# A two-layer graph kernel on one core: its set-up reordered between VectorE, ScalarE and GpSimd

## What was changed

The two no-edge passes move ahead of the split of q, so that GpSimd's first parts run beside it; the adjacency tiles are loaded earlier for it. The three casts of the split become element-wise maxima of a value with itself. ScalarE loads the exponential's table with a small operation at the start, copies d out of PSUM beside hid, and sends q to DRAM after those copies. q's range is taken ahead of d's maximum. TensorE's restart (its first adjacency sums) no longer waits for the matmul with d's maximum, nor for low_d by a semaphore of its own; that matmul and the making of f go into the first pair, which VectorE runs ahead of its loop.

```diff
 SyncE
             for c in range(NX):
                 sp.dma_start(xT_all[...], xT[...]).then_inc(xT_in[c], 16)
+            for r in range(2):
+                sp.dma_start(adj_in[:, r, :], adjT[r * P:(r + 1) * P, :]).then_inc(adj_arrived[r], 16)
             sp.dma_start(ident_sb[:, :], ident).then_inc(later_in, 16)
             sp.dma_start(pick_in, pick).then_inc(later_in, 16)
-            for r in range(2):
-                sp.dma_start(adj_in[:, r, :], adjT[r * P:(r + 1) * P, :]).then_inc(adj_arrived[r], 16)
 TensorE
-            nc.tensor.matmul(ps[0:H, 7, 0:P], d_max[:, :], ident_sb[:, :], start=True, stop=True).then_inc(d_rows_mm, 1)
-            pe.wait_ge(zeroed, 6)
-            pe.wait_ge(d_diag_ready, 1)
-            nc.tensor.matmul(ps[:, 0, 0:H], ones[:, :], top_diag[:, :], start=True, stop=True).then_inc(d_top_mm, 1)
+            nc.tensor.matmul(ps[0:H, 1, 0:P], d_max[:, :], ident_sb[:, :], start=True, stop=True).then_inc(d_rows_mm, 1)
             pe.wait_ge(hid_ready, NT // HT)
+            pe.wait_ge(d_ready, NT // HT)
             pe.wait_ge(q_rows_in, 2 * 16)
-            pe.wait_ge(setup_ready, 1)
             pe.wait_ge(id_ready, 2)
+            def largest_d():
+                pe.wait_ge(zeroed, 6)
+                pe.wait_ge(d_diag_ready, 1)
+                nc.tensor.matmul(ps[:, 0, 0:H], ones[:, :], top_diag[:, :], start=True, stop=True).then_inc(d_top_mm, 1)
...
                     next_head(ib, q, h)
+                    if s == 1 and start and not previous:
+                        largest_d()
 ScalarE
+            act.wait_ge(zeroed, 4)
+            nc.scalar.activation(table_col[:, :], hx_tile[:, D:DV], ACT.Exp)
             act.wait_ge(heads_ready, 1)
...
-            act.wait_ge(q_summed, QC)
-            for c in range(4):
-                act.dma_start(q_dram[...], q_all[...]).then_inc(q_out, 16)
             for i in range(NT // HT):
                 act.wait_ge(hid_mm, i + 1)
                 nc.scalar.copy(hid[...], ps[...]).then_inc(hid_ready, 1)
+                nc.scalar.copy(d_all[...], ps[...]).then_inc(d_ready, 1)
...
-            act.wait_ge(f_exp_ready, 1)
-            nc.scalar.activation(f_all[:, :], f_all[:, :], ACT.Exp).then_inc(f_ready, 1)
+            act.wait_ge(q_summed, QC)
+            for c in range(4):
+                act.dma_start(q_dram[...], q_all[...]).then_inc(q_out, 16)
...
+                    if s == 2 and first:
+                        act.wait_ge(f_exp_ready, 1)
+                        nc.scalar.activation(f_all[:, :], f_all[:, :], ACT.Exp).then_inc(f_ready, 1)
 VectorE
+            no_edges(0, 0)
+            no_edges(0, 1)
             dve.wait_ge(q_summed, QC)
-            link(nc.vector.tensor_copy(q_parts[:, 0, :], q_all))
+            link(nc.vector.tensor_tensor(q_parts[:, 0, :], q_all, q_all, ALU.max))
             dve.sem_inc(q_split, 1)
             link(nc.vector.tensor_tensor(q_rest, q_all, q_parts[:, 0, :], ALU.subtract))
-            link(nc.vector.tensor_copy(q_parts[:, 1, :], q_rest))
+            link(nc.vector.tensor_tensor(q_parts[:, 1, :], q_rest, q_rest, ALU.max))
             dve.sem_inc(q_split, 1)
             link(nc.vector.tensor_tensor(q_rest, q_rest, q_parts[:, 1, :], ALU.subtract))
-            nc.vector.tensor_copy(q_parts[:, 2, :], q_rest).then_inc(q_split, 1)
-            no_edges(0, 0)
-            no_edges(0, 1)
-            for i in range(NT // HT):
-                dve.wait_ge(hid_mm, i + 1)
-                dve.wait_ge(hid_ready, i + 1)
-                nc.vector.tensor_copy(d_all[...], ps[...]).then_inc(d_ready, 1)
+            nc.vector.tensor_tensor(q_parts[:, 2, :], q_rest, q_rest, ALU.max).then_inc(q_split, 1)
+            tick(nc.vector.tensor_reduce(q_range[:, 0:1], q_all, AX.X, ALU.max))
+            link(nc.vector.tensor_reduce(q_range[:, 1:2], q_all, AX.X, ALU.min))
             dve.wait_ge(d_ready, NT // HT)
             nc.vector.tensor_reduce(d_max[...], d_all[...], AX.X, ALU.max).then_inc(d_max_ready, 1)
...
-            dve.sem_inc(setup_ready, 1)
             dve.wait_ge(d_rows_mm, 1)
-            link(nc.vector.tensor_reduce(d_top[:, :], ps[0:H, 7, 0:P], AX.X, ALU.max))
-            nc.vector.tensor_scalar(top_diag[:, :], ident_sb[0:H, 0:H], d_top[:, 0:1], None, ALU.mult).then_inc(d_diag_ready, 1)
-            dve.wait_ge(d_top_mm, 1)
-            link(nc.vector.tensor_tensor(heads(f_all[:, :]), heads(d_all[:, :]), each_tile(ps[:, 0, 0:H]), ALU.subtract))
-            nc.vector.tensor_tensor(heads(f_all[:, :]), heads(f_all[:, :]), each_tile(w_f[:, :]), ALU.mult).then_inc(f_exp_ready, 1)
-            tick(nc.vector.tensor_reduce(q_range[:, 0:1], q_all, AX.X, ALU.max))
-            link(nc.vector.tensor_reduce(q_range[:, 1:2], q_all, AX.X, ALU.min))
+            link(nc.vector.tensor_reduce(d_top[:, :], ps[0:H, 1, 0:P], AX.X, ALU.max))
+            nc.vector.tensor_tensor(top_diag[:, :], ident_sb[0:H, 0:H], d_top[:, 0:1].to_broadcast([H, H]), ALU.mult).then_inc(d_diag_ready, 1)
...
+                    if s == 3 and first:
+                        dve.wait_ge(d_top_mm, 1)
+                        link(nc.vector.tensor_tensor(heads(f_all[:, :]), heads(d_all[:, :]), each_tile(ps[:, 0, 0:H]), ALU.subtract))
+                        nc.vector.tensor_tensor(heads(f_all[:, :]), heads(f_all[:, :]), each_tile(w_f[:, :]), ALU.mult).then_inc(f_exp_ready, 1)
...
-            with dve.Fori(0, PAIRS // 2) as jj:
+            two_pairs(0, 0, True)
+            with dve.Fori(1, PAIRS // 2) as jj:
                 two_pairs(0, jj)
```

More of the change, by code:

```diff
@@ L143, in gnn_kernel @@
         eps_col = sb("eps_col", [P, 1])
+        table_col = sb("table_col", [P, 1])
         score_top = sb("score_top", [P, 2])
@@ L200, in gnn_kernel @@
         f_ready = sem("f_ready")
-        setup_ready = sem("setup_ready")
         h_tile_ready = sem("h_tile_ready")
@@ L686, in both_signs @@
                 nc.scalar.activation(vals[:, r, IB:2 * IB], vals[:, r, 0:IB], ACT.Abs, scale=1.0 / ALPHA).then_inc(abs_ready, 1)
-            act.wait_ge(q_summed, QC)
-            for c in range(4):
-                act.dma_start(q_dram[:, c * QC * HALF:(c + 1) * QC * HALF], q_all[c * HP + H:c * HP + 2 * H, :]).then_inc(q_out, 16)
             for i in range(NT // HT):
@@ L694, in _ @@
                                ps[:, i % 3 * 2:i % 3 * 2 + 2, :].rearrange("p b (t f) -> p b t f", t=2)[:, :, :, 0:F]).then_inc(hid_ready, 1)
+                nc.scalar.copy(d_all[:, i * HT * H:(i + 1) * HT * H].rearrange("p (b t h) -> p b t h", t=2, h=H),
+                               ps[:, i % 3 * 2:i % 3 * 2 + 2, :].rearrange("p b (t f) -> p b t f", t=2)[:, :, :, F:F + H]).then_inc(d_ready, 1)
                 if i == 2:
@@ L700, in _ @@
                     both_signs((i - 3) // 2, (i - 3) // 2)
-            act.wait_ge(f_exp_ready, 1)
-            nc.scalar.activation(f_all[:, :], f_all[:, :], ACT.Exp).then_inc(f_ready, 1)
+            act.wait_ge(q_summed, QC)
+            for c in range(4):
+                act.dma_start(q_dram[:, c * QC * HALF:(c + 1) * QC * HALF], q_all[c * HP + H:c * HP + 2 * H, :]).then_inc(q_out, 16)
             act.wait_ge(q_out, 4 * 16)
@@ L709, in leave, with pair @@
                     nc.scalar.copy(agg[:, g, bass.ds(ib * IB + b * HALF, HALF)], acc[:, g, b, :]).then_inc(agg_ready[g], 1)
-            def pair(ib, kp, r, previous=False):
+            def pair(ib, kp, r, previous=False, first=False):
                 for s in range(SLOTS):
@@ L725, in block_weights @@
                 kp = ib * PAIRS
-                pair(ib, kp, 0, previous)
+                pair(ib, kp, 0, previous, not previous)
                 pair(ib, kp + 1, 2)
@@ L916, in _ @@
             sign = [dve.snap(nc.vector.value_load(w_sign[0:1, h:h + 1], min_val=0, max_val=1) * IB) for h in range(H)]
+            no_edges(0, 0)
+            no_edges(0, 1)
             dve.wait_ge(q_summed, QC)
-            link(nc.vector.tensor_copy(q_parts[:, 0, :], q_all))
+            link(nc.vector.tensor_tensor(q_parts[:, 0, :], q_all, q_all, ALU.max))
             dve.sem_inc(q_split, 1)
             link(nc.vector.tensor_tensor(q_rest, q_all, q_parts[:, 0, :], ALU.subtract))
-            link(nc.vector.tensor_copy(q_parts[:, 1, :], q_rest))
+            link(nc.vector.tensor_tensor(q_parts[:, 1, :], q_rest, q_rest, ALU.max))
             dve.sem_inc(q_split, 1)
             link(nc.vector.tensor_tensor(q_rest, q_rest, q_parts[:, 1, :], ALU.subtract))
-            nc.vector.tensor_copy(q_parts[:, 2, :], q_rest).then_inc(q_split, 1)
-            no_edges(0, 0)
-            no_edges(0, 1)
-            for i in range(NT // HT):
-                dve.wait_ge(hid_mm, i + 1)
-                dve.wait_ge(hid_ready, i + 1)
-                nc.vector.tensor_copy(d_all[:, i * HT * H:(i + 1) * HT * H].rearrange("p (b t h) -> p b t h", t=2, h=H),
-                                      ps[:, i % 3 * 2:i % 3 * 2 + 2, :].rearrange("p b (t f) -> p b t f", t=2)[:, :, :, F:F + H]).then_inc(d_ready, 1)
```

(9 more changed lines are left out.)

## The computation

```python
def layer0(x, adj, W, attn_src, attn_dst, edge_W, edge_b, ...):      # H = 8, D = 16, ALPHA = 0.2
    h = (x @ W.T).reshape(n, H, D)
    a_src = einsum('nhd,hd->nh', h, attn_src)
    a_dst = einsum('nhd,hd->nh', h, attn_dst)
    attn = a_src[:, None, :] + a_dst[None, :, :]
    attn = attn + adj[:, :, None] * edge_W[:, 0] + edge_b
    attn = where((adj > 0)[:, :, None], attn, -inf)
    attn = where(attn >= 0, attn, ALPHA * attn)
    attn = softmax(attn, axis=1)
    h_out = einsum('ijh,jhd->ihd', attn, h).reshape(n, H * D)
    y = h_out @ fuse_W.T + fuse_b
    ...
```

## The kernel as it stood

| | before |
|---|---|
| median of 3 runs | 1719.55 us (1717.41 to 1721.67) |
| the profiled execution | 1721.6 us, span 1719.8 us |
| granted TensorE clock, mean | 0.976 of full speed |
| busy: VectorE (DVE) | 1551.4 us, 90% |
| busy: ScalarE (ACT) | 1495.3 us, 87% |
| busy: TensorE matmul (PE) | 1424.4 us, 83% |
| busy: GpSimd (POOL) | 915.3 us, 53% |
| chain that ended last, by engine | DVE 39%, PE 33%, issue 22% |

### One profiled run, no edit

How to read it: one execution, slowest core, us unless ns; L and a number is a source line. 1 busy time by engine, 2 the same in 40 slices (tenths; PEclk the granted TensorE clock), 3 DMA queues, 4 the chain that set the end, 5 groups by cost and what they waited for, 6 DMA issues and landing times.

```text
span 1719.8 us, 38042 instructions
## 1 busy us (share of the span) xinstructions
PE 1424.4 (83%) x13254; PEld 622.1 (36%) x13318; DVE 1551.4 (90%) x1570; ACT 1495.3 (87%) x1543; POOL 915.3 (53%) x674
## 2 busy tenths in 40 slices
PE   5888888888888888888888888888888875989987
PEld 3222222222222222222222222222222255989986
DVE  4999999999999999999999999999999976667665
ACT  2999999999999999999999999999999965766764
POOL 3666666666666667666666676666666721000000
PEclk8899999999999999999999999999999997999998
DMA  5011111111111211111112111111211115867764
GB/s 165 29 58 53 57 49 49 49 50 51 50 49 50 73 49 49 50 51 50 50 59 77 58 50 51 51 49 49 74 49 49 50 28 197 298 239 247 267 234 132
DMA packets 50131, 147.77 MB, mean 86 GB/s; under 512 B 6600, under 2 KB 15304, under 8 KB 50024
## 3 DMA queue, kind: packets, MB, share of 16 engines
q1 hardware_dynamic: 50008, 146.84, 25.4%
q10 hardware_dynamic: 64, 0.13, 0.1%
HBM read 144.26 MB, written 2.69 MB: 85 GB/s over the span
## 4 chain that ended last, share of the span: by engine, by line
DVE 39%; PE 33%; issue 22%; DVEq 2%; ACT 2%; DMA 1%; ACTq 0%; SPq 0%; POOL 0%
DVE big L975 35%; PE ps L657 12%; PE ps L529 10%; PE ps L536 5%; PE ps L550 5%; DVEq L973 2%; ACT big L833 1%; DVE big L1226 1%; PE ps L596 1%; DVE fifth L1177 1%; ACT big L847 1%; DVE big L1246 1%; DMA agg<-adjT 0%; DVEq L975 0%; PE ps L501 0%
## 5 line engine op out<-in xcount | busy, mean ns | idle before, releaser
L975 DVE SCALAR_TENSOR_TENSOR big<-ps,low_d,fifth 128x1024 f32<-128x1024 f32 x1024 | 1232.4, 1276 | 33.5 <-PE ps L536 31.8
L715 ACT ACTIVATE big<-big,w_exp 128x1024 f32<-128x1024 f32 x1024 | 1152.0, 1144 | 80.8 <-DVE big L975 55.9
L550 PE MATMUL ps<-big,h_tile 128*32 128x256 f32 x8192 | 629.9, 391 | 0.0
L536 PE MATMUL ps<-q_rows,pick_sb 24*128 24x512 bf16 x2048 | 399.6, 387 | 169.9 <-DVE big L975 169.9
L424 POOL TENSOR_TENSOR fifth<-fifth,adj_in 128x1024 f32<-128x1024 f32 x130 | 331.2, 2567 | 379.1 <-DVE fifth L889 379.1
L536 PEld LDWEIGHTS ps<-q_rows,pick_sb 24*128 24x128 bf16 x2048 | 96.2, 91 | 645.3 <-DVE big L975 562.2
L550 PEld LDWEIGHTS ps<-big,h_tile 128*32 128x32 f32 x8192 | 175.6, 108 | 226.7 <-issue 190.9
L657 PE MATMUL ps<-fifth,big 128*128 (+1 forms) x2048 | 241.3, 282 | 18.9 <-DVE big L1226 18.9
L431 POOL TENSOR_TENSOR rest<-rest 128x1024 bf16<-128x1024 f32 x130 | 246.9, 1899 | 10.2
L657 PEld LDWEIGHTS ps<-fifth,big 128*128 128x128 f32 x2048 | 239.9, 199 | 20.3 <-issue 15.6
L429 POOL TENSOR_TENSOR rest<-adj_in 128x1024 f32<-128x1024 f32 x130 | 246.0, 1892 | 0.0
(11 more groups left out here) (130 smaller groups left out, 315.7 us busy)
## 6 DMA issues: line engine op xcount, KB each, us to landing
adj_in<-adjT SPq DMA_DIRECT2D x128, 512.0 KB, 3.6
agg<-adjT SPq DMA_DIRECT2D x128, 512.0 KB, 4.6
z_wide<-z_inv_rows SPq DMA_DIRECT2D x32, 128.0 KB, 4.3
big<-xT SPq DMA_DIRECT2D x4, 512.0 KB, 5.4
adj_in<-x SPq DMA_DIRECT2D x4, 512.0 KB, 4.2
out<-big SPq DMA_DIRECT2D x8, 256.0 KB, 4.5
big<-pick SPq DMA_DIRECT2D x1, 512.0 KB, 6.9
q_rows<-part_dram SPq DMA_DIRECT2D x2, 192.0 KB
```

The costliest lines, as they stand in the source:

```text
L536: last = nc.tensor.matmul(z_ps[:, q, b, :], pick_sb[b * HP:b * HP + QT, h, :], q_rows[b * HP:b * HP + QT, ib * IB + b * HALF:ib * IB + (b ...
L550: last = nc.tensor.matmul(acc[c * HP:(c + 1) * HP, g, b, half * QUART:(half + 1) * QUART], h_tile[:, q, g * HG + c, :], weights[:, q, g * ...
L715: nc.scalar.activation(weights[:, q, h, :], weights[:, q, h, :], ACT.Exp, scale=w_exp[:, h:h + 1]).then_inc(weight_ready, 1)
L975: nc.vector.scalar_tensor_tensor(out=weights[:, q, h, :], in0=z_ps[:, q, :, :].rearrange("p b n -> p (b n)"), scalar=low_d[:, bass.ds((jt ...
```

## Measured

New time over old: 1.0051, so slower.

The change makes the kernel slower by 0.5%: 1727.63 us (median of 6 runs, 1725.59 to 1729.33) against 1718.15 us (6 runs, 1716.29 to 1721.67), a ratio of 1.0051 with a 95% interval of 1.0039 to 1.0063.

A forecast was written before the change was run, and what follows sets the result against it. Nothing saturated: a set-up chain of short steps, then one pace, the pair bound by TensorE from the first gather. About 8 us gained, most given back through f, leaving 2.7 us: 1716.9 us, between 1712.5 and 1720.5 us.

The forecast's parts named there:

- The step that failed: In q's split, three casts of 0.69 us become passes of 1.23 us, so the split ends near 21.2 us.
- The way to the other side: VectorE's passes and GpSimd's parts hold each other up: five waits of about 1 us, 1722 us; slower 0.09.
- likely case: First score pass near 32.8 us, first gather near 48.3 us, kernel 1716.9 us; the same 0.69.
- The return of gain through f: f, made inside the first pair, delays GpSimd and h_tile: of about 8 us, 2.7 us remains at the gather.
- The estimate of the transfers: Behind q's split, q_rows is issued near 25.6 us, against 25.25 us before, and lands near 29.4 us.
- The first score pass "about 8 us earlier": At the end of the set-up, VectorE's first score pass starts near 32.8 us instead of 40.77 us.
- a microsecond ahead of the first pair reaches the end: A microsecond saved in the set-up, ahead of the first pair, should reach the kernel's end.
- one pace: From VectorE's first score pass, at 40.77 us before the change, the kernel runs at one pace.

## Review

### Why the prediction was wrong

- **The main cause of the slower kernel: VectorE and GpSimd now take turns in q's split.** The change starts GpSimd's adjacency work beside the split. There, the split's passes took 2.68 to 3.17 us (four of five) instead of 1.23 us, and the split ended at 29.19 us instead of 20.82 us. With GpSimd made to wait for the end of the split, and ScalarE's two passes over its results moved behind, each pass took 1.23 us and the kernel 1719.28 us; the changed kernel had taken 1727.63 us. With the overlap (and the maxima) alone put into the kernel before, it took 1724.58 us, against 1719.54 us without.
- **The step that failed** is the one that made three casts of 0.69 us into passes of 1.23 us and so ended the split near 21.2 us. It priced the new passes by a row in which GpSimd was idle. With GpSimd idle the price was right: the split then ended at 21.76 us. Beside GpSimd the five passes took 12.66 us instead of 6.15 us (the sum of their lengths against 5 times 1.23 us), and the second no-edge pass, 2.35 us where the first took 0.69 us, held the split's start to 16.18 us, 0.5 us after q was ready.
- **The way to the other side was named, but under-priced and thought unlikely.** The prediction said that the two engines could hold each other up, put five waits of about 1 us on it and 1722 us, and gave slower a chance of 0.09. The mechanism was right; four waits of 1.45 to 1.94 us measured it, 6.5 us in sum and not 5. The trace of the kernel before already had it: the pass that makes low_d took 1.32 us there beside GpSimd (31.18 to 32.50 us, a GpSimd pass ending at 32.22 us), and 0.42 us in the changed kernel with GpSimd idle; the 8x8 product for d's largest value took 1.30 us there, and 0.22 us with the overlap alone put into that kernel, where GpSimd was idle by then. The prediction quoted the first of these and still built its likely case on passes that ran free.
- **What the Trainium skill has on it.** Its page "SBUF — State Buffer", section "Who interferes with whom", says: "A DVE instruction with two SBUF inputs contends with a GpSimd instruction that reads SBUF". It also says that an element-wise operation of two tensors contends when both lie in SBUF, and that a reduction on trn2 never does. The trace agrees: the maxima and subtractions were held, each ending 1.08 us after a GpSimd pass, while q's range, a reduction, took its usual 1.21 us beside a GpSimd pass that ran from 28.19 to 30.95 us. Turning a cast into a maximum of a tensor with itself gives it two inputs in SBUF, so by this rule it does not get out of GpSimd's way.
- **The return of gain through f was right, and nearly its size.** The prediction had GpSimd start late because f is made in the first pair, and the first gather wait for h_tile: 8 us gained at the first score pass and 2.7 us left at the gather, so 5.3 us given back. The gather waited 3.50 us. Making f ahead of the pair brought it 4.1 us earlier with the overlap in place (58.32 to 54.19 us) and 4.6 us earlier without it (51.61 to 46.99 us).
- **The estimate of the transfers was right up to the issue, and about 1 us short behind it.** q_rows was issued 4.5 us after the end of the split (29.19 to 33.71 us), as in the kernel before (20.82 to 25.25 us). It was to land 3.8 us after its issue; with GpSimd's work put behind the split, TensorE's first adjacency sum waited for it until 31.27 us, 4.8 us after the issue at 26.48 us.
- **The first score pass "about 8 us earlier" failed even without the overlap in the split.** With GpSimd's work put behind the split, it started at 35.64 us, 5.1 us and not 8 us earlier. VectorE had next to no idle time from the split on, but GpSimd then held up the small passes that follow the split: those for low_d and for the fused weights took 2.20, 1.72 and 2.00 us instead of 0.42 to 0.43 us. TensorE's first head was done at 34.15 us there, so without these waits too it would not have been 8 us. The first gather came at 51.61 us there, and the prediction had 48.3 us.
- **That a microsecond ahead of the first pair reaches the end held, but "one pace" behind it did not.** Between kernels with the same loop the time followed the first gather: undoing the overlap brought the gather 6.7 us and the time 8.35 us, making f ahead of the pair 4.1 us and 3.9 us. Between the kernel before and the changed one the loop itself differs: 6.0 us less from the first gather to layer 0's last score pass, and 5.0 us more behind it in the traces. The prediction put both at nothing; that they nearly cancel is luck, and their cause is open.

The terms add up in the start of the first gather. With both costs undone it lies 4.0 us ahead of the kernel before; f in the pair adds 4.6 us, the overlap another 6.7 us (51.61 to 58.32 us): 7.3 us behind. The times follow the same order: 1715.16, 1719.28 and 1727.63 us.

### What to carry to other kernels

Before work of GpSimd is moved beside VectorE's, look which of VectorE's passes have two inputs in SBUF, or run fast like the no-edge passes (0.69 us alone, 2.35 us beside GpSimd), and price a wait for each: here 0.9 to 1.9 us, where a GpSimd pass alone took 1.9 us. The reductions, and the score passes that take one input from PSUM, showed no such wait here. The hint is in the trace beforehand: one operation with two lengths, the longer one ending with or just behind a pass of the other engine. And when a start is moved earlier, check what the loop behind it waits for next: here f, which was moved later in the same change.

### What was not expected of the hardware

- The turns are strict, and they show as busy time. Four VectorE passes in a row ended 1.08 us after the GpSimd pass beside them, and GpSimd's passes stretched from 1.9 us to 2.76 to 2.87 us, yet the profile lists 0.15 us of idle time of VectorE ahead of one of them and none ahead of the others: its busy time alone does not tell work from waiting.
- A tiny operation waits too, and nearly as long as a large one: the 8x8 product took 1.42 us beside GpSimd, in the kernel where GpSimd starts behind the split, and 0.15 us in the changed kernel with GpSimd idle.
- The score passes of the loop (one input in PSUM, one in SBUF) took 1276 ns on average before and after, none over 1.29 us, with GpSimd busy for 53% of the span: they showed no such wait.
